# Row sums of exponentials taken from a column of ones, and transposed exponentials copied by two engines

**Profiler page.** The page is one execution under the profiler, slowest core; times in us unless marked ns, Lnnn a source line. Parts: engine busy times, 40 slices in busy tenths (PEclk is TensorE's granted clock), DMA queues, the critical chain, the costliest instruction groups (busy, mean ns, idle before and its releaser), DMA issues. The chain is left out here.

```text
span 2427.9 us, 34921 instructions
## 1 busy us (share of the span) xinstructions
PE 1907.2 (79%) x13155; PEld 1390.7 (57%) x13155; DVE 1343.5 (55%) x2867; ACT 940.4 (39%) x2583; POOL 407.5 (17%) x390
## 2 busy tenths in 40 slices
PE   7788787878887585045999899999998788886891
PEld 3555576767666332034567786568775666665560
DVE  6788744444354534873474542664626479457445
ACT  2122242423342124600372831564624852862232
POOL 0344410000000000413352000340001002003005
PEclk9999989998999687567999999899999899899895
DMA  5000055050500100003000000000002201001334
GB/s 177 1 0 1 1 205 206 1 206 1 206 1 1 39 0 0 0 1 115 1 2 10 9 1 1 1 1 1 1 2 60 71 17 36 1 1 35 121 107 117
DMA packets 66714, 106.73 MB, mean 44 GB/s; under 512 B 13792, under 2 KB 48823, under 8 KB 66551
## 3 DMA queue, kind: packets, MB, share of 16 engines
q1 hardware_dynamic: 63194, 96.04, 11.8%
q0 software_dynamic: 3072, 8.39, 1.1%
q10 hardware_dynamic: 288, 0.13, 0.0%
HBM read 52.20 MB, written 52.35 MB: 43 GB/s over the span
## 5 line engine op out<-in xcount | busy, mean ns | idle before, releaser
L587 ACT ACTIVATE second_P<-banks,second_most 128x120 f32<-128x120 f32 (+2 forms) x512 | 193.3, 418 | 34.7 <-DVE second_most L625 29.8
L609 POOL TENSOR_TENSOR second_P<-second_P,second_ri 128x256 f32<-128x256 f32 (+1 forms) x128 | 102.7, 828 | 184.9 <-DVE second_ri L630 184.7
L625 DVE TENSOR_REDUCE second_most<-banks 128x2 f32<-128x256 f32 (+1 forms) x192 | 104.1, 584 | 52.6 <-PE banks L513 52.5
L625 DVE TENSOR_REDUCE third_most<-banks 128x2 f32<-128x512 f32 x128 | 81.1, 684 | 90.6 <-PE banks L501 90.4
L587 ACT ACTIVATE third_P<-banks,third_most 128x256 f32<-128x256 f32 x256 | 118.4, 492 | 15.3 <-DVE third_most L625 15.3
L1774 POOL TENSOR_TENSOR sq_out<-S,q 128x512 f32<-128x512 f32 x64 | 90.5, 1421 | 182.3 <-ACT S L1756 182.3
L587 ACT ACTIVATION_READ_ACCUMULATOR second_P<-banks,second_most 128x1 f32 x512 | 118.4, 233 | 0.0
L501 PE MATMUL banks<-second_kT,second_qT 16*128 16x120 f32 (+2 forms) x1024 | 99.6, 323 | 1.3 <-issue 1.1
L208 ACT ACTIVATE second_P<-banks 128x512 f32<-128x512 f32 x24 | 14.5, 603 | 220.8 <-PE banks L199 154.5
L249 POOL TENSOR_TENSOR first_rstd<-first_mv,minus_half 128x2 f32<-128x2 f32 x32 | 22.5, 702 | 460.5 <-DVE first_mv L237 460.5
L527 PE MATMUL banks<-ident,second_P 128*128 128x128 f32 (+1 forms) x640 | 97.2, 298 | 0.0
(11 more groups left out here) (464 smaller groups left out, 4787.0 us busy)
## 6 DMA issues: line engine op xcount, KB each, us to landing
rows<-zero_rows SPq DMA_DIRECT2D x4, 9728.0 KB, 30.6
xr<-rows SPq DMA_DIRECT2D x47, 128.0 KB, 2.0
rows<-yr SPq DMA_DIRECT2D x47, 128.0 KB, 1.7
first_mask_u<-in_mask SPq DMA_DIRECT2D x16, 240.0 KB, 2.9
first_maskT_u<-in_maskT SPq DMA_DIRECT2D x8, 480.0 KB, 6.1
xT_all<-in_xT SPq DMA_DIRECT2D x4, 512.0 KB, 6.3
x_all<-in_x SPq DMA_DIRECT2D x1, 2048.0 KB, 14.1
f<-in_w2f SPq DMA_DIRECT2D x2, 1024.0 KB, 9.3
```

Of the source, the lines that this page charges most:

```text
L587: act.activation(b.P[s][:, at_j, cols], ps[:, at_j, cols], ACT.Exp, bias=b.most[s][:, at_j, n * TILES + t:n * TILES + t + 1], accum_out=b. ...
L609: pool.tensor_tensor(exps, exps, b.ri[s][:, t, head:head + 2].unsqueeze(2) .to_broadcast([P, 2, cols.stop - cols.start]), ALU.mult).then_i ...
L625: dve.tensor_reduce(dst, src, X, ALU.max, negate=True).then_inc(g(L + "_mx", s), 1)
```

**Old kernel.**

- median of 3 runs: 2431.7 us
- profiled execution, own time / span: 2429.67 / 2427.9 us
- PE busy over the span: 1907.2 us (79%)
- DVE busy: 1343.5 us (55%)
- ACT busy: 940.4 us (39%)
- POOL busy: 407.5 us (17%)
- 1186 to 1520 us (layer 2, samples 0 to 3), PEclk: 0.95 to 1.00
- 1856 to 1940 us: PE, DVE, ACT busy of 84 us, PEclk: 66.6, 41.5, 71.6 us, 0.91
- 2020 to 2100 us: PE, DVE, ACT busy of 80 us, PEclk: 70.2, 57.6, 39.3 us, 0.94
- 2100 to 2180 us: PE, DVE, ACT busy of 80 us, PEclk: 65.9, 38.2, 60.6 us, 0.89

**Task.**

```python
def cross_2(query, key, mask):                     # L2x
    q, k, v = heads(query @ Wq.T), heads(key @ Wk.T), heads(key @ Wv.T)
    logits = where(mask, q @ k.T * 16 ** -0.5, -1e9)
    w = softmax(logits) * mask
    return (w / maximum(w.sum(-1, keepdims=True), 1e-9)) @ v @ Wo.T
def self_3(x):                                     # L3a
    q, k, v = heads(x @ W_qkv + b_qkv)
    q, k = q * cos + rotate_half(q) * sin, k * cos + rotate_half(k) * sin
    return softmax(q @ k.T * 16 ** -0.5) @ v @ W_out + b_out
```

**Change tried.** Where `halves == 1`, `accum_out` is left out. Column 16 of each value slot is set to 1.0, so that the product of exponentials and values holds the row sum in that column; the sum is read from PSUM (with the floor for L2x), inverted and multiplied in after the last unit. `alone` is gone: L3a's banks are copied like the others', one by ScalarE and one by VectorE. GpSimd sets the ones in layer 3, VectorE again for each sample in L2x, where the buffer is shared with L2a. The sizes and places of the units stay as they were.

```diff
@@ -438,10 +438,8 @@
-    def __init__(self, L, keys, places, halves=1, mask=None, ob=1, alone=False):
+    def __init__(self, L, keys, places, halves=1, mask=None, ob=1):
         self.L, self.keys, self.halves, self.mask, self.ob = L, keys, halves, mask, ob
-        self.alone = alone
         self.per = 2 if len(keys) == 1 else 1
         self.work = [(range(c, c + self.per), (j, j + 1)) for c in range(0, HC, self.per) for j in (0, 2)]
         self.units = len(self.work)
@@ -529,8 +527,7 @@
         yield at + u * h.unit + h.at_value
         pe.wait_ge(g(L + "_pT", s), g.at(L + "_pT", u + 1))
-        if not h.alone:
-            pe.wait_ge(g(L + "_pT2", s), g.at(L + "_pT2", u + 1))
+        pe.wait_ge(g(L + "_pT2", s), g.at(L + "_pT2", u + 1))
         values = values_of_heads if h.halves == 1 else values_of_halves
         values(pe, b, s, h, v, chunks, js).then_inc(g(L + "_pv", s), 1)
     yield at + h.last
@@ -586,11 +583,12 @@
             head = 4 * chunks[n] + js[at_j]
             act.activation(b.P[s][:, at_j, cols], ps[:, at_j, cols], ACT.Exp,
                            bias=b.most[s][:, at_j, n * TILES + t:n * TILES + t + 1],
-                           accum_out=b.ri[s][:, t, head:head + 1]).then_inc(g(L + "_e", s), 1)
+                           accum_out=b.ri[s][:, t, head:head + 1] if h.halves == 2 else None)\
+               .then_inc(g(L + "_e", s), 1)
         yield at + u * h.unit + h.at_out_of
-        banks, ks = (2 if h.alone else 1), h.keys[0][1]
-        act.wait_ge(g(L + "_pt", s), g.at(L + "_pt", 2 * u + banks))
-        act.activation(b.PT[s][0:ks, 0:banks, :], ps[0:ks, 0:banks, :], ACT.Copy).then_inc(g(L + "_pT", s), 1)
+        act.wait_ge(g(L + "_pt", s), g.at(L + "_pt", 2 * u + 1))
+        ks = h.keys[0][1]
+        act.activation(b.PT[s][0:ks, 0, :], ps[0:ks, 0, :], ACT.Copy).then_inc(g(L + "_pT", s), 1)
     if h.halves == 1:
         yield at + h.last + 2.6
         act.wait_ge(g(L + "_ont", s), g.at(L + "_ont", 1))
@@ -628,11 +626,10 @@
             dve.wait_ge(g(L + "_e", s), g.at(L + "_e", len(h.cells) * (u + 1)))
             head = 4 * chunks.start + js[0]
             dve.reciprocal(ri[:, :, head:head + 2], ri[:, :, head:head + 2]).then_inc(g(L + "_r", s), 1)
-        if not h.alone:
-            yield at + u * h.unit + h.at_out_of
-            dve.wait_ge(g(L + "_pt", s), g.at(L + "_pt", 2 * u + 2))
-            ks = h.keys[0][1]
-            dve.tensor_copy(b.PT[s][0:ks, 1, :], ps[0:ks, 1, :]).then_inc(g(L + "_pT2", s), 1)
+        yield at + u * h.unit + h.at_out_of
+        dve.wait_ge(g(L + "_pt", s), g.at(L + "_pt", 2 * u + 2))
+        ks = h.keys[0][1]
+        dve.tensor_copy(b.PT[s][0:ks, 1, :], ps[0:ks, 1, :]).then_inc(g(L + "_pT2", s), 1)
         yield at + u * h.unit + h.at_output
         dve.wait_ge(g(L + "_pv", s), g.at(L + "_pv", u + 1))
         if h.halves == 2:
@@ -641,14 +638,14 @@
             dst = b.oS[s][:, :, :].rearrange("p (c a) n -> p c a n", a=2)[:, chunks.start:chunks.stop, js[0] // 2, :]
             dve.tensor_copy(dst, ps[:, 0, 0:h.per * P].rearrange("p (c n) -> p c n", n=P)).then_inc(g(L + "_o", s), 1)
     if h.halves == 1:
-        yield at + h.last + 0.5
-        dve.wait_ge(g(L + "_e", s), g.at(L + "_e", len(h.cells) * h.units))
-        if floor:
-            link(dve.tensor_scalar(ri, ri, floor, None, ALU.max))
-        link(dve.reciprocal(ri, ri))
         yield at + h.last + 1
         rows = ps[:, 0:TILES, :].rearrange("p a n -> p (a n)").rearrange("p (h t w) -> p t h w", t=TILES, w=SLOT)
         dve.wait_ge(g(L + "_ot", s), g.at(L + "_ot", 1))
+        if floor:
+            link(dve.tensor_scalar(ri, rows[:, :, :, DH], floor, None, ALU.max))
+            link(dve.reciprocal(ri, ri))
+        else:
+            link(dve.reciprocal(ri, rows[:, :, :, DH]))
         dve.tensor_tensor(b.oN[s][:, :, :].rearrange("p t (h w) -> p t h w", w=DH), rows[:, :, :, 0:DH],
                           ri.unsqueeze(3).to_broadcast([P, TILES, NH, DH]), ALU.mult).then_inc(g(L + "_on", s), 1)
@@ -692,11 +689,14 @@
     return dve.tensor_tensor(dst, src, bias, ALU.add)
-def context_dve(dve, g, b, s, L, at, bias=None):
+def context_dve(dve, g, b, s, L, at, bias=None, again=False):
     yield at + 3.9
     dve.wait_ge(g(L + "_pkv", s), g.at(L + "_pkv", 1))
+    if again:
+        dve.memset(b.vn[s][0:SK, 0, :].rearrange("p (h w) -> p h w", w=SLOT)[:, :, DH], 1.0)
     kv = b.ps[s][0:SK, CROSS_BANKS[L]["kv"], :]
     of = lambda name: heads_of(bias[name][0:SK, :]) if bias else None
     plus_bias(dve, slots(b.k_tok[s][0:SK, 0, :]), heads_of(kv[:, 0:D]), of("k")).then_inc(g(L + "_kt", s), 1)
@@ -2139,9 +2139,12 @@
 def clear_slots(pool, b, cleared):
     for s in range(len(b.q_tok)):
         for a in (b.q_tok[s], b.k_tok[s], b.vn[s]):
             pool.memset(a[:, :, :], 0.0).then_inc(cleared, 1)
+        pool.wait_ge(cleared, 4 * s + 3)
+        pool.memset(b.vn[s][:, :, :].rearrange("p t (h w) -> p t h w", w=SLOT)[:, :, :, DH], 1.0).then_inc(cleared, 1)
 def load_context(sp, g, b, n, s):
@@ -2629,7 +2632,7 @@
                 s, gn, at = n % STREAMS, Sample(g, n, n // STREAMS, SECOND), place(n)
                 yield from causal_dve(dve, link, gn, b, s, at + causal)
                 yield from norm_dve(dve, link, gn, b, s, "L2a", 0, at + causal_end)
-                yield from context_dve(dve, gn, b, s, "L2x", at + causal_end)
+                yield from context_dve(dve, gn, b, s, "L2x", at + causal_end, again=True)
                 yield from cross_dve(dve, gn, b, s, "L2x", at + causal_end)
                 yield from units_dve(dve, link, gn, b, s, h2x, at + cross, 1e-9)
                 yield from norm_dve(dve, link, gn, b, s, "L2x", 1, at + cross_end, valid=valid)
@@ -2698,7 +2701,7 @@
         b.iota, row_sb2 = sb("iota", [P, NE]), sb("row_sb2", [P, D])
         b.w, b.wo = {"L3a": w3}, {"L3a": w3o}
-        h3a = Units("L3a", [(0, P), (P, P)], (1.2, 1.5, 2, 0, 1.1, 1, 0.8, 0.6), alone=True)
+        h3a = Units("L3a", [(0, P), (P, P)], (1.2, 1.5, 2, 0, 1.1, 1, 0.8, 0.6))
         b.heads = {"L3a": h3a}
         wide = lambda name: d[name].partition_broadcast(P)
         experts = lambda name, first, n: d[name][first:first + n]
@@ -2811,7 +2814,7 @@
                 s, gn, at = n % STREAMS, Sample(g, n, n // STREAMS, THIRD), place(n)
                 if n < STREAMS:
                     yield at
-                    dve.wait_ge(g("cleared"), 3 * s + 3)
+                    dve.wait_ge(g("cleared"), 4 * s + 4)
                     dve.wait_ge(g("in_rope"), landed["rope"])
                 yield from rotary_dve(dve, link, gn, b, s, at + rotary)
                 add_bias(dve, link, gn, b, s, None, row_o[:, :])
```

**Outcome.** New time over old: 0.9869, so faster.

The changed kernel takes 2400.4 us (median of 4 runs, 2392.56 to 2401.91) where the kernel before, in the same comparison, took 2429.4 us (median of 4, 2425.32 to 2431.85). The ratio is 0.9869, with a 95% interval of 0.9843 to 0.9894: 29 us less, faster beyond the uncertainty of the measurement. In a later comparison the same pair gave 0.9823 (0.9803 to 0.9844). In another comparison one of the 17 runs of the kernel before took 5094.17 us; the ratios leave it out.

The account below looks back on a forecast made before the run. The prediction took the gain to be at most the 55 us that TensorE waited for the copies. Its terms, 33 - 10 + 3 = 26 us less, gave 2406 us, between 2388 and 2425 us.

Parts of the forecast that it names:

- ScalarE sets the pace: Layer 3's self-attention units: ScalarE's exponentials and copy take about 2.9 us a unit, falling to about 2.1 us.
- 0.09 us a cell: ScalarE time really freed by dropping an accumulator read recorded with 0.2 us; 0.36 us a unit.
- without a gap: Layer 3's self-attention: four exponentials, 0.45 us apart, and the 1.06 us copy follow one another on ScalarE with no idle time.
- Layer 2 has only 13.3 us of this wait: Layer 2's cross-attention: TensorE waits only 13.3 us for ScalarE's copy, against 41.9 us in layer 3's self-attention.
- at most the 55 us that TensorE waited: Both attentions: the gain cannot exceed TensorE's 55 us of waits for the copies, though 50 us are taken from ScalarE.
- 33 us, 60% of the waits for ScalarE's copies: Both attentions: 60% of the 55 us that TensorE waited for copies was taken to come back, 33 us.
- 3 us from the clock: Attention stretches: the granted clock, 0.86 to 0.91, may rise a little with fewer waits, bringing 3 us.
- 10 us given back behind the last unit and in VectorE's queue: Reciprocal and floor at each sample's end, and longer waits for VectorE's result copies (11.0 us before), cost 10 us.
- The way to a slower kernel: VectorE's copies queue behind its 1.3 us pairs of maxima, costing 29 us, about 2437 us; chance of slower 0.06.

**Why the prediction was right, and which of its terms were not.**

The prediction said 2406 us, 26 us less, from 2388 to 2425 us. The change brought 29 us (2429.4 to 2400.4 us, ratio 0.9869, 0.9843 to 0.9894) and in a second comparison 40 us (2430.8 to 2390.9 us).

**The main cause** is that ScalarE no longer reads its accumulator behind each exponential of the two uncausal attentions. With the reads put back in both, and one copy for both banks in layer 3, the kernel took 2433.3 us, as long as before. Without the reads in layer 2's cross-attention it took 2417.5 us (15.8 less), and without those in layer 3's self-attention also 2401.0 us (16.5 less); beside it the kernel before took 2431.6 us. The split of the copy between ScalarE and VectorE took off another 11.8 us where both kernels ran side by side (2402.6 and 2390.9 us) and 5.6 us where layer 3's reads were still there, which is not clear of the noise. Across two comparisons it did not show at all (0.9869 with it in one, 0.9869 without it in the other), but the changed kernel alone differs by 11 us between two comparisons (0.9869 and 0.9823). So the two sets of reads are shown to be worth about 32 us together, and the split is shown to be a gain, of a size that stays uncertain.

**ScalarE sets the pace: right.** TensorE's wait for ScalarE's copy in layer 3 fell from 41.9 to 15.4 us. Freed was 0.09 us a cell, as forecast: starts lay 0.45 us apart in layer 3 and lie (3.02 - 1.57) / 4 = 0.36 us apart now, 0.33 and 0.25 us in layer 2. But "without a gap", with 2.9 us for each unit of two heads, was wrong. The round of four units took 13.7 us, 3.4 us a unit, and had a hole on ScalarE of 1.25 us, in which it waited for transposes that TensorE did at a low clock.

**Layer 2 has only 13.3 us of this wait, and a wait is the most that its removal can bring: wrong.** Removing the reads of layer 2 alone brought 15.8 us, more than all of the wait recorded there, although the wait itself fell only to 4.5 us. The difference of two medians is uncertain by some 7 us, but the traces say the same: layer 2's two stretches of value products fell from 125.9 to 110.0 us in the changed kernel, by 7.8 us of idle and 8.1 us of busy time of TensorE. The forecast counted on "at most the 55 us that TensorE waited" for the copies. A wait is no upper bound where the clock changes with it. Behind a wait of 1.93 us TensorE's 16 transposes took 3.31 us at a granted clock of 0.56; behind one of 0.46 us they took 1.97 us at 1.00. Of the 3.1 us that this round became shorter, 1.5 us are the wait and 1.6 us are the clock. The round after it had the same wait of 1.93 us before the change and no slow transposes (1.96 us), so the wait alone does not settle the clock. The Trainium skill, in "TensorE: Matmul & The Clock Gate", section "What's actually happening", describes a gate between the clock and the array that follows how busy the array has been of late, with the levels 1.2 and 2.4 GHz; the trace agrees, with 0.56 behind the wait of the first of these two rounds and 1.00 once TensorE had been busy again.

**33 us, 60% of the waits for ScalarE's copies: right in size, by an assumed share.** These waits of the weight loads fell from 41.9 and 13.3 us to 15.4 and 4.4 us, by 35.4 us or 64%. The 60% had been assumed for want of anything better.

**3 us from the clock: the term that was mis-sized.** In the four stretches of value products TensorE's busy time, for the same instructions, fell from 296.1 to 285.7 us, so 10.5 us came from the clock; in the profile of the second comparison it fell to 281.1 us, 15.1 us. A slow spell costs some 1.6 us a round (transposes and scores of 3.31 + 1.42 against 1.97 + 1.15 us in layer 2; rounds of 12.66 against 11.04 us in layer 3). In layer 3 every one of the twelve full rounds before had it, and six of the twelve after. But the clock also gave something back: the first four samples of layer 3 ran at 0.85 instead of 0.91, and between the two halves of layer 3's self-attention 97.4 instead of 94.2 us passed, at 0.93 instead of 0.98. Outside the four stretches 7.3 us were lost in all (5.0 us in the second profile), and over the whole profiled execution TensorE's busy time did not change (1907.2 and 1907.5 us). No run shows whether that loss belongs to the change or to the single execution.

**10 us given back behind the last unit and in VectorE's queue: about its size.** The work behind the last unit cost 1.7 us, between -2 and 7 us (ratio 1.0011, 0.9993 to 1.0029). The waits for VectorE's result copies in layer 3 grew from 11.0 to 17.4 us. That is 8 us. Over the four stretches idle time of TensorE fell by 24.6 us (21.8 us in the second profile), beside the forecast 33 - 10 = 23 us. That the total came within 3 us as well is partly luck: 10.5 us of clock, where 3 were forecast, stood against 7.3 us lost elsewhere, which were not forecast, and in the second comparison the total was 14 us off.

**The way to a slower kernel**, TensorE waiting for VectorE's half of the transposed exponentials, did not come about: in most of the rounds VectorE's copy (0.69 us) starts before ScalarE's (0.61 us) or while it runs, and TensorE's waits before the value products are put down to ScalarE (15.4 us in all). The forecast time of this case was also added up wrongly: 29 us above 2406 us is 2435, not 2437 us.

**Still open** is what decides whether a round has a slow spell once the waits are short. With one program, rounds of 11.04 and 12.66 us follow each other without a visible difference in what precedes them, and in the kernel before a wait of 1.93 us (layer 2) and one of 1.58 us (layer 3's first round) were followed by transposes at full clock, though most such waits were not; the runs of the changed kernel spread over 9 us in one comparison and 10 us in the other, and this may be why.

**What to carry to other kernels.**

Look at the longest single wait of TensorE in a round, not only at the sum of its waits, and read the granted clock of the work just behind it: a wait of 1.9 us was paid once as waiting and in some rounds almost once more as slow matmuls. A row sum that a product with a column of ones gives for nothing (the slot had unused columns) is cheaper than `accum_out`, if ScalarE's chain of small exponentials is what TensorE waits for; with 128x120 cells the read made each a third more expensive. Compare TensorE's busy time over the same instructions too: what it loses is clock, what the rest of the stretch loses is waiting. Time a part that is worth half a per cent side by side with the kernel that lacks it: across two comparisons the split's 12 us did not show.

**What the runs showed of the hardware.**

The accumulator read is recorded with 0.19 to 0.36 us, but lengthens ScalarE's chain by 0.08 to 0.09 us, since it begins before its exponential ends. The engine's busy time fits: it fell by 75 us, of which 64 x (1.03 - 0.61) = 27 us are the half copies that VectorE took over, and the other 48 us are 0.09 us for each of 512 reads.

Exponentials in a row start 0.25 us apart with 120 elements a partition and 0.36 us apart with 256, so the additional element costs (0.3625 - 0.251) / 136 = 0.82 ns and the rest, 0.15 us, is fixed. The Trainium skill states 0.833 ns for an element of ScalarE, whatever the function ("ScalarE: Activation LUTs", section "Step-by-step: what each stage is for"); the trace agrees.

Most slow spells are short: the granted clock was 0.56 from 1375.2 to 1378.4 us and 1.00 from 1381.3 us. In the changed kernel one was longer, at 0.50 from 1873.1 to 1886.6 us, although TensorE's last waits before it were only 1.16 and 0.42 us. The spells are hidden in the clock of the whole span, 0.894 before and 0.895 after, which did not move although the changed stretches of layer 2 rose from 0.95 and 0.92 to 1.00, while the first four samples of layer 3 fell from 0.91 to 0.85.
